# Fused decoder layer: cross-attention scores made once and the probabilities turned on TensorE, instead of scores made twice

## The diff under test

- Scores are made once, in fp32, with queries on the partitions. A product contracts over 64 rows; the two heads of a pair lie in the two halves of the array's rows, by `tile_position`.
- VectorE reduces two tiles (128x1024) at once. ScalarE takes the exponential with the maximum as bias and has the row sums from `accum_out`. VectorE takes the reciprocal of two columns, and GpSimd multiplies each 128x512 tile of probabilities by it.
- TensorE turns the 16 blocks of 128x128 of a unit, and ScalarE and VectorE each copy half of them out of PSUM. The context products stay as they were, and ScalarE copies their result out.
- The second set of scores, the split into high and low parts, the turned maxima, the sums over partitions, GpSimd's sums and the reciprocals of 128x256 tiles are gone. The context of a unit follows two iterations behind its scores, not three.
- In the self-attention, both output projections of batch 0 are issued in round 14, and its norm is applied in round 16. Three bf16 products of ones are issued in each of rounds 16 to 18, and two in each step of the first unit and in two steps of the second.

```diff
...
+            def normalised(n, qt):
+
+                pool.wait_ge(xrcp_sb, 2 * n + qt + 1)
+                for hh in range(2):
+                    g.tensor_scalar(Pq[:, n % 2, qt, hh, :], Pq[:, n % 2, qt, hh, :], xrcp[:, n % 2, qt, hh:hh + 1], None,
+                                    ALU.mult).then_inc(xnorm_sb, 1)
...
-                if r in (14, 15):
-                    attn_proj(r - 14)
-                if r == NROUND - 2:
+                if r == 14:
+                    attn_proj(0)
+                    attn_proj(1)
+                if r == 2 * NGRP:
+                    pe.wait_ge(qm_sb, NGRP)
                     normed_T(0, x1, 0, 7)
-                if r == NROUND - 1:
+                if r == 2 * NGRP + 1:
                     pe.wait_ge(nT_sb[0], 1)
                     normed_T(0, x1, 1, 7)
+                if r >= 2 * NGRP:
+                    pe.wait_ge(max_sb, 2 * NGRP)
+                    keep_warm(3, 0)
...
+            def xscores(n, qt):
+
+                b, s = n // NPAIR, n % NQ
+                if qt == 0:
+                    pe.wait_ge(xq_sb, n + 1)
+                if n == 0 and qt == 0:
+                    pe.wait_ge(max_sb, 2 * NGRP)
+                    pe.wait_ge(kvT_sb, 2)
+                if n == 0 and qt == 1:
+                    pe.wait_ge(exp_sb, 2 * NGRP)
+                if n >= 1:
+                    pe.wait_ge(xexp_sb, 4 * (n - 1) + 2 * qt + 2)
+                for hh in range(2):
+                    rows = slice(DC * hh, DC * hh + DC)
+                    mm = pe.matmul(bank(2 * qt + hh), Qx[rows, s, qt * P:(qt + 1) * P], kvT[rows, b * LK:(b + 1) * LK],
+                                   start=True, stop=True, tile_position=(DC * hh, 0))
+                mm.then_inc(xs_ps, 1)
...
+            def probs_T(n, qt, hh):
+
+                if n == 0 and qt == 0:
+                    if hh == 0:
+                        pe.wait_ge(rcp_sb, NGRP)
+                    else:
+                        pe.wait_ge(U_out, NPAIR)
+                else:
+                    pe.wait_ge((xT_act, xT_dve)[hh], 2 * n + qt)
+                pe.wait_ge(xnorm_sb, 4 * n + 2 * qt + hh + 1)
+                for kc in range(NKC):
+                    mm = pe.transpose(ps[:, 4 + hh, kc * P:(kc + 1) * P], Pq[:, n % 2, qt, hh, kc * P:(kc + 1) * P], ident)
+                mm.then_inc(xT_ps, 1)
...
+            def xpv(n):
+
                 b = n // NPAIR
                 if n >= 1:
+                    pe.wait_ge(ctxn_sb, n)
+                for kc in range(NKC):
+                    for hh in range(2):
+                        mm = pe.matmul(ps[DC * hh:DC * hh + DC, 6, 0:SEQ], kv_dup[:, NKC * b + kc, 0, :],
+                                       probs[:, n % 2, kc, hh * SEQ:(hh + 1) * SEQ], start=(kc == 0), stop=(kc == NKC - 1))
+                mm.then_inc(xpv_done, 1)
...
+            for n in range(NUNIT + 2):
                 for r in range(4):
                     if n == 0 and r == 0:
                         attn_pv(NGRP - 1)
+                    if n == 0 and r == 1:
                         attn_sum(NGRP - 1)
+                    if n < NUNIT and r % 2 == 0:
+                        xscores(n, r // 2)
+                    if n == NUNIT and r % 2 == 0:
+                        for p in range(3 * (r // 2), 3 * (r // 2) + 3):
+                            out_proj(2, p)
+                            out_proj(3, p)
+                    if 1 <= n <= NUNIT and r in (1, 3):
+                        for hh in range(2):
+                            probs_T(n - 1, r // 2, hh)
+                    if r == 1 and n + 2 < NUNIT:
+                        query(n + 2)
 
                     if n in (2, 3) and r == 0:
                         attn_proj(n)
+                    if n == 0 or (n == 1 and r < 2):
+                        keep_warm(2, 7)
...
+                if n >= 2:
+                    xpv(n - 2)
+                if n == NUNIT:
+                    for e in range(4):
+                        scaled_T(0, e)
...
+            def query_out(n):
                 act.wait_ge(q_ps, n + 1)
...
+            def xexp(n, qt):
+
+                act.wait_ge(xmax_sb, 2 * n + qt + 1)
+                if n >= 2:
+                    act.wait_ge(xT_ps, 4 * (n - 2) + 2 * qt + 2)
+                for hh in range(2):
+                    a.activation(Pq[:, n % 2, qt, hh, :], ps[:, 2 * qt + hh, :], ACT.Exp, bias=xmneg[:, n % 2, qt, hh:hh + 1],
+                                 accum_out=xsums[:, n % 2, qt, hh:hh + 1]).then_inc(xexp_sb, 1)
+
+            def turned(n, qt):
+                act.wait_ge(xT_ps, 4 * n + 2 * qt + 1)
+                if n == 0:
                     act.wait_ge(pv_done, NGRP)
+                if n >= 2:
                     act.wait_ge(xpv_done, n - 1)
+                a.activation(probs[:, n % 2, :, qt * P:(qt + 1) * P], ps[:, 4, :].rearrange("p (k q) -> p k q", k=NKC),
+                             ACT.Copy).then_inc(xT_act, 1)
+
+            def context_out(n):
+                b, p = n // NPAIR, n % NPAIR
+                act.wait_ge(xpv_done, n + 1)
+                a.activation(ctxn[:, p, b * SEQ:(b + 1) * SEQ], ps[:, 6, 0:SEQ], ACT.Copy).then_inc(ctxn_sb, 1)
...
+            for n in range(NUNIT + 1):
+                if n == 0:
+                    attn_ct(NGRP - 1)
+                if n >= 3:
+                    context_out(n - 3)
                 for r in range(4):
+                    if 1 <= n <= NUNIT and r in (0, 2):
+                        turned(n - 1, r // 2)
+                    if n < NUNIT and r in (0, 2):
+                        xexp(n, r // 2)
+                    if r == 1 and n + 2 < NUNIT:
+                        query_out(n + 2)
...
+
+                    dve.wait_ge(proj_ps[k], 2 if (k, t) == (0, 0) else t + 1)
...
+                if r == 2 * NGRP:
+                    norm_apply(0, 0, x1)
+                    norm_apply(0, 1, x1)
...
+            def xmax(n, qt):
+                dve.wait_ge(xs_ps, 2 * n + qt + 1)
+                v.tensor_reduce(xmneg[:, n % 2, qt, :], ps[:, 2 * qt:2 * qt + 2, :], AX.X, ALU.max,
                                 negate=True).then_inc(xmax_sb, 1)
...
+            def turned(n, qt):
+                dve.wait_ge(xT_ps, 4 * n + 2 * qt + 2)
+                if n == 0:
+                    dve.wait_ge(pv_done, NGRP)
                 if n >= 2:
...
+            def xrecip(n, qt):
+                dve.wait_ge(xexp_sb, 4 * n + 2 * qt + 2)
+                v.reciprocal(xrcp[:, n % 2, qt, :], xsums[:, n % 2, qt, :]).then_inc(xrcp_sb, 1)
...
+            for n in range(NUNIT + 1):
+                if n == NPAIR + 3:
                     norm_stats(1, 0, ps[:, 7, 0:SEQ], x1)
+                if n == NPAIR + 6:
                     routing(0)
+                if n == NUNIT:
+                    for e in range(4):
+                        scaled(0, e)
                 if n < NUNIT:
                     xmax(n, 0)
+                if n == 0:
+                    reciprocals(NGRP - 1)
+                if n >= 1:
+                    turned(n - 1, 0)
+                if n < NUNIT:
+                    xrecip(n, 0)
+                if n == NPAIR + 4:
                     norm_apply(1, 0, x2)
                     norm_stats(1, 1, ps[:, 7, 0:SEQ], x1)
                 if n in (4, 5):
                     norm_apply(0, n - 2, x1)
                 if n < NUNIT:
                     xmax(n, 1)
+                if n >= 1:
+                    turned(n - 1, 1)
                 if n < NUNIT:
...
+                    xrecip(n, 1)
...
```

More of the change, by code:

```diff
@@ L129, in decoder_layer @@
         ctxn = sb("ctxn", [P, NPAIR, T], scope=late)
[L130 to L136, removed]
+        Qx = sb("Qx", [P, NQ, SEQ], scope=late)
+        Pq = sb("Pq", [P, 2, 2, 2, LK], scope=late)
+        xmneg = sb("xmneg", [P, 2, 2, 2], scope=late)
+        xsums = sb("xsums", [P, 2, 2, 2], scope=late)
+        xrcp = sb("xrcp", [P, 2, 2, 2], scope=late)
         sil = sb("sil", [P, 3, SEQ], scope=late)
@@ L213, in decoder_layer @@
         q_ps = sem("q_ps")
[L214 to L217, removed]
+        xq_sb = sem("xq_sb")
+        xs_ps = sem("xs_ps")
         xmax_sb = sem("xmax_sb")
[L219 to L223, removed]
-        xexp_sb = sem("xexp_sb")
-        xadd_sb = sem("xadd_sb")
-        xlast_sb = sem("xlast_sb")
-        xsum_done = sem("xsum_done")
+        xexp_sb = sem("xexp_sb")
+        xrcp_sb = sem("xrcp_sb")
+        xnorm_sb = sem("xnorm_sb")
+        xT_ps = sem("xT_ps")
+        xT_act = sem("xT_act")
+        xT_dve = sem("xT_dve")
         xpv_done = sem("xpv_done")
-        xrcp_sb = sem("xrcp_sb")
         ctxn_sb = sem("ctxn_sb")
@@ L371, in _ @@
             pool.wait_ge(cn_sb, 8)
[L373 to L391, removed]
+            def normalised(n, qt):
[3 more added lines that the diff above has]
+                                    ALU.mult).then_inc(xnorm_sb, 1)
+            for n in range(NUNIT):
                 if n in (3, 4):
```

(185 more changed lines are left out.)

101 lines of the change are left out of this document (14 added, 87 removed).

## The program it belongs to

```python
q_r = jnp.einsum('bshq,hqr->bhsr', q_big, W_qr)
k_r = jnp.einsum('bld,hdr->bhlr', kv_rope, W_kr)
scores = jnp.einsum('bhsr,bhlr->bhsl', q_r, k_r)
attn = jax.nn.softmax(scores, axis=-1)
ctx_c = jnp.einsum('bhsl,bld->bhsd', attn, kv_rope)
ctx_lat = jnp.einsum('bhsd,hkd->bshk', ctx_c, w_kc_kv)
out = ctx_lat.reshape(b, s, H * K) @ Wo.T
```

## Baseline

| | before |
|---|---|
| time, median of 3 runs | 280.37 us (280.11 to 281.51) |
| the profiled execution | 282.05 us, its span 279.5 us |
| TensorE products busy | 252.7 us (90%) |
| VectorE busy | 188.7 us (67%) |
| ScalarE busy | 132.9 us (48%) |
| GpSimd busy | 104.7 us (37%) |
| first query product of the cross-attention starts | 84.91 us |
| first ScalarE copy of a query | 88.67 us |
| first product of the mixture's layers (`up(0)`) starts | 248.47 us |
| one 128x512 product in fp32r, back to back at full clock | 0.23 us |
| one fp32 product with 256 columns, back to back at full clock, as two records | 0.43 us |
| the 16 records of one unit's fp32 context products (L741) | 1.88 us |
| reciprocal of a 128x256 tile on VectorE (L1207), 16 of them | 1.756 us each |

### One profiled run, no edit

The page is one execution under the profiler, slowest core; times in us unless marked ns, Lnnn a source line. Parts: engine busy times, 40 slices in busy tenths (PEclk is TensorE's granted clock), DMA queues, the critical chain, the costliest instruction groups (busy, mean ns, idle before and its releaser), DMA issues.

```text
span 279.5 us, 4563 instructions
## 1 busy us (share of the span) xinstructions
PE 252.7 (90%) x1682; PEld 173.7 (62%) x1682; DVE 188.7 (67%) x338; ACT 132.9 (48%) x276; POOL 104.7 (37%) x132
## 2 busy tenths in 40 slices
PE   7999999999999699998889988899896999798691
PEld 3667666667655377665656656677663776476570
DVE  3394467556234958877777779773759599756884
ACT  1514566444235236666555565545334434346480
POOL 4569511112112406775354654446245353002022
PEclk9999999999856979999999999999998899999997
DMA  7999000000001740000000000000000000000011
GB/s 258 421 418 402 7 0 2 4 0 4 0 1 60 129 96 0 2 0 0 2 0 0 2 2 0 0 2 0 0 2 0 0 1 2 1 0 2 0 39 38
DMA packets 4341, 13.27 MB, mean 47 GB/s; under 512 B 480, under 2 KB 992, under 8 KB 4192
## 3 DMA queue, kind: packets, MB, share of 16 engines
q1 hardware_dynamic: 3888, 10.90, 10.0%
q0 software_dynamic: 288, 1.57, 3.0%
q10 hardware_dynamic: 144, 0.52, 0.5%
HBM read 14.04 MB, written 0.52 MB: 52 GB/s over the span
## 4 chain that ended last, share of the span: by engine, by line
PE 62%; DVE 25%; ACT 6%; issue 4%; POOL 1%; POOLq 0%; ACTq 0%
DVE xrcp L1207 8%; PE ps L741 6%; PE ps L476 6%; PE ps L669 5%; PE ps L689 4%; DVE xs L1250 4%; DVE xmneg L1189 3%; PE ps L756 3%; PE ps L690 3%; PE ps L585 3%; ACT QA L994 3%; PE ps L525 3%; PE ps L716 3%; PE ps L548 3%; PE ps L717 3%
## 5 line engine op out<-in xcount | busy, mean ns | idle before, releaser
L1004 ACT ACTIVATE probs<-ps 128x512 f32<-128x512 f32 x64 | 38.2, 598 | 55.7 <-PE ps L717 55.1
L1189 DVE TENSOR_REDUCE xmneg<-ps 128x1 f32<-128x512 f32 x64 | 42.9, 685 | 14.3 <-PE ps L690 14.0
L385 POOL TENSOR_TENSOR psums<-psums,probs 128x512 f32<-128x512 f32 x30 | 38.5, 1283 | 17.2 <-ACT probs L1004 15.0
L689 PE MATMUL ps<-KA,QA 128*128 128x512 f32 x64 | 30.6, 478 | 10.4 <-DVE xmneg L1189 10.3
L381 POOL TENSOR_TENSOR psums<-probs 128x512 f32<-128x512 f32 x15 | 19.2, 1279 | 46.9 <-ACT probs L1004 46.9
L741 PE MATMUL ps<-probs,kv_dup 128*64 128x256 f32 x256 | 32.8, 400 | 0.0
L994 ACT ACTIVATE QA<-ps 64x256 fp32r<-64x256 f32 x64 | 24.2, 378 | 14.5 <-PE ps L669 13.3
L1207 DVE RECIPROCAL xrcp<-ps 128x256 f32<-128x256 f32 x16 | 28.1, 1756 | 3.9 <-PE ps L728 3.6
L1182 DVE TENSOR_TENSOR QB<-ps,QA 64x256 fp32r<-64x256 f32 x32 | 13.4, 419 | 21.5 <-ACT QA L994 21.0
L938 ACT ACTIVATE probs<-ps 128x1024 f32<-128x1024 f32 x16 | 16.4, 1023 | 23.7 <-PE ps L491 23.7
L716 PE MATMUL ps<-QA,KA 128*128 128x512 f32 x64 | 26.6, 415 | 0.0
(11 more groups left out here) (137 smaller groups left out, 468.9 us busy)
## 6 DMA issues: line engine op xcount, KB each, us to landing
wu_sb<-in_wu SPq DMA_DIRECT2D x4, 640.0 KB, 11.1
wm_sb<-in_wm SPq DMA_DIRECT2D x4, 512.0 KB, 11.9
wb_sb<-in_wb SPq DMA_DIRECT2D x4, 384.0 KB, 10.0
wa_sb<-in_wa SPq DMA_DIRECT2D x4, 256.0 KB, 9.5
w13T<-in_w POOLq DMA_DIRECT2D x1, 1024.0 KB, 8.1
f_sb<-in_f ACTq DMA_DIRECT2D x1, 512.0 KB, 4.6
kvb_sb<-in_kvb SPq DMA_DIRECT2D x1, 512.0 KB, 7.5
x_nat<-in_x_rows SPq DMA_DIRECT2D x1, 512.0 KB, 15.4
```

Of the source, the lines that this page charges most:

```text
L385: g.tensor_tensor(psums[:, s, :], psums[:, s, :], probs[:, s, kc, :], ALU.add).then_inc(xadd_sb, 1)
L689: pe.matmul(o, QA[:, s, hh, q], KA[:, b * LK:(b + 1) * LK], start=True, stop=False)
L1004: a.activation(probs[:, n % 2, kc, :], ps[:, 2 + u % 2, :], ACT.Exp).then_inc(xexp_sb, 1)
L1189: v.tensor_reduce(xmneg[:, n % 4, qt, hh:hh + 1], ps[:, u % 2, :], AX.X, ALU.max, negate=True).then_inc(xmax_sb, 1)
```

## A guess before measuring

The prediction took TensorE to bound the new units at 6.25 us of work, 6.7 us with waiting: 27 us saved, 6 us given back, some 3 us gained at the start, net 24 us, giving 256 us, range 246 to 270.

## Timing with the edit

New time over old: 0.9026, so faster.

The kernel with the change takes 253.4 us (median of 4 runs) against 280.6 us. The ratio is 0.9026, with a 95% interval of 0.8994 to 0.9057: 27 us less. The profiled execution of after took 253.19 us, its span is 251.5 us.

The account below looks back on a forecast made before the run.

Parts of the forecast that it names:

- TensorE's work is about 7.2 us a unit before: Cross-attention unit before, 8.42 us: about 7.2 us is TensorE work, the rest waiting for VectorE, with its 1.77 us reciprocal.
- The terms named for it: TensorE per unit before: sixteen fp32r products at 0.23 us, query 0.87, context 1.88, sums 0.43, turned maxima 0.22.
- Two row groups overlap, so the four score products take 1.75 us; sixteen transposes take 1.75 us: New cross-attention unit on TensorE: overlapping score products take 1.75 us rather than 3.5; transposes, two per 0.22 us, take 1.75.
- 6.25: TensorE's forecast sum per new unit, in us: query 0.87, scores 1.75, transposes 1.75, context 1.88.
- The row that the forecast rested on: Self-attention profile: eight records in different row groups took 2.00 us, eight query records near the same low clock 3.74.
- With some waiting, 6.7 us a unit: New cross-attention unit: waits for single-buffered banks bring it to 6.7 us, 1.7 less per unit, 27 us in all.
- GpSimd's four passes cost at most 1.28 us each: New unit on GpSimd: four passes over 128x512, at most 1.28 us each by its sums, 5.1 us, below TensorE's sum.
- I give back 6 us for projections and norms that now add to the sum, and gain 3 us at the start from copies and subtractions gone: Between units, about 18 us of TensorE work partly filled idle time: 6 us lost; at the units' start some 3 us gained.
- the low clock: Self-attention profile: the forecast noted its compared product and query records ran near the same low clock.
- The experts behind stay as they are: Experts behind the cross-attention stage: no change in their time; TensorE sets the end of the stage.
- The sum of 24 us: Whole kernel: net gain of 24 us, from 27 us in the units, 6 us given back and some 3 us gained.

## Afterwards

### Why the prediction was right, and where its terms were off

The prediction was 256 us in a range of 246 to 270 us, and 253.4 us was measured. **The main cause** was named: before the change, a unit of the cross-attention took 8.42 us of which TensorE worked only part. Once per unit the work went in a loop: query on TensorE, copy on ScalarE, then subtraction, a 1.77 us reciprocal, context and maxima on VectorE, then the score products. Now a unit is 6.91 us of TensorE's work without a gap. With the reciprocal of the kernel before cut to 16 of 256 columns, and TensorE's work untouched, the unit fell to 7.35 us and the kernel from 280.2 to 265.7 us. So of the 1.5 us saved per unit 1.07 us was TensorE's waiting and 0.44 us its work. With the new cross-attention alone and the self-attention left as it was, the kernel took 258.0 us when the granted clock fell ahead of the units, 22 us less than before, and 253.7 us when it did not.

Point by point:

- *TensorE's work is about 7.2 us a unit before.* It was 7.35 us. The terms named for it add to 7.08 us; most of the rest is one score product right behind the column-tiled sums, which takes 0.42 us, not 0.23. Four score products of 0.23 us taken off each unit of before shortened it by 0.48 us only, from 8.42 to 7.94 us: the waits, not the work, set the time.
- *Two row groups overlap, so the four score products take 1.75 us; sixteen transposes take 1.75 us.* The overlap came: one pair of 64-row products over 512 columns costs 0.86 us when it follows its like (with every pair issued twice, two take 1.92 us and one took 1.06 us). The step that was mis-sized is what comes between unlike products: a pair behind something else takes 1.06 us, and eight transposes take 1.02 us behind scores but 0.87 us behind a full 128-row product. So the scores are 2.12 us and the transposes 2.04 us in place of 1.75 each, 0.66 us more, and 6.25 + 0.66 is the measured 6.91 us. The row that the forecast rested on hinted at it: the products in different row groups took 2.00 us, more than half of the 3.74 us beside them. The Trainium skill (TensorEngine Tiling (Array Packing), Key Properties) states that changing the tiling mode drains TensorE; the trace agrees, with 0.15 to 0.20 us at the changes between scores and other products.
- *With some waiting, 6.7 us a unit.* There was no waiting in the middle units: 6.91 us is all work. Two errors met, 0.45 us of waiting that did not exist and 0.66 us of work not seen, and it is luck that they nearly cancel.
- *GpSimd's four passes cost at most 1.28 us each.* This bound, taken from its sums of two tiles, failed: multiplying one tile by a column of scalars took 1.57 us, 6.3 us of a 6.91 us unit. It did no harm in the middle. Half the columns took 0.93 us, left the unit at 6.91 us and saved 2.6 us at the fill and drain of the pipeline. Had TensorE needed less than 6.3 us a unit, GpSimd would have been next to set the time.
- *I give back 6 us for projections and norms that now add to the sum, and gain 3 us at the start from copies and subtractions gone.* Both terms act between the end of the first two query products and `up(0)`. There the saving of a middle unit alone gives 16 x 1.51 = 24.2 us, and 22.4 us were gained: 1.8 us given back, where the two terms together make 3. But about 3 us of the 22.4 are two falls of the granted clock in the profiled execution of before (0.54 and 0.55 for 3.5 us each), which after does not have. At the same clock some 5 us were given back. How the 5 us divide between projections, the start and the end was not separated. Sixteen times the saving of a middle unit is itself only a rule of thumb: up to the eighth unit 3.0 us were gained, behind the query of the last 9.1 us. There the context also follows its scores by two iterations and no longer by three, which no run changed alone.
- *What stands ahead of the units was given no gain.* This is the term that the forecast lacked, 6 us: the first two query products ended at 82.60 us, not 88.65 us. They took 1.73 us, not 3.74 us, because the granted clock was full and no longer at half (1.2 GHz). The prediction had seen the low clock and priced nothing for it. The fall costs 4 us or more: the new cross-attention with the old self-attention took 258.0 us when the clock fell to 0.54 between 77 and 84 us, and 253.7 us at a mean clock of 0.994.
- *The experts behind stay as they are.* They did, 31.0 and 31.5 us.

The sum of 24 us against 27 us measured was thus right in its main term and had errors on both sides, most of which cancelled. What stays open is the clock. The earlier projections and norm, and not the products of ones, went with the full clock (without the products of ones: 253.2 us, clock 1.00 from 70 to 112 us). But the old arrangement was also seen once at a full clock, so the arrangement does not force the fall. Whether it makes it likelier, and which part of it would, a few runs cannot show.

### What to carry to other kernels

An engine that is busy for 90% can still be waiting in every iteration: take the start of one piece in the chain of waits and of the same piece an iteration later, and subtract the work between them. Here the fix that paid was to shrink a 128x256 reciprocal to two columns by putting queries on the partitions, even though TensorE got sixteen transposes per unit for it. When products of different tiling follow each other, as scores and transposes do here, add the 0.15 to 0.20 us per change that this trace shows, and group like with like. And look at the granted clock of both traces before you put a difference down to the code: here one fall of it was worth 4 of the 27 us.

### What the runs showed of the hardware

- GpSimd took 1.57 us to multiply 128x512 fp32 by a per-partition scalar and 1.28 us to add two such tiles: fewer inputs did not make it faster.
- A change between 64-row score products and full products or transposes cost 0.15 to 0.20 us on TensorE; two pairs in a row paid it once. A pair of 64-row products over 512 columns in the two halves of the array took 0.86 us behind its like, as long as two full 128-row products over 256 columns (0.87 us), each of them four records.
- An exponential with row sums is two records on ScalarE: 0.68 us for the 128x512 tile and 0.20 us for reading the sums.
- The granted clock of one and the same kernel differed between executions: before took 275.5 us at a mean of 0.986 and 281.5 us at 0.958.
